# Cross-attention with a mixture-of-experts layer: setup reordered, half of the keys and all values projected inside the first attention steps

**Profiler page.** The page is one execution under the profiler, slowest core; times in us unless marked ns, Lnnn a source line. Parts: engine busy times, 40 slices in busy tenths (PEclk is TensorE's granted clock), DMA queues, the critical chain, the costliest instruction groups (busy, mean ns, idle before and its releaser), DMA issues.

```text
span 421.4 us, 7552 instructions
## 1 busy us (share of the span) xinstructions
PE 352.2 (84%) x2592; PEld 296.1 (70%) x2592; DVE 250.0 (59%) x789; ACT 171.6 (41%) x342; POOL 246.7 (59%) x202
## 2 busy tenths in 40 slices
PE   0778889989989898730399999999999999999950
PEld 0466566766667665330389899998989999898950
DVE  4956888898898989764133544354454434445320
ACT  2445557766766665412132323223232332324200
POOL 9515230001775777767004868778686877868484
PEclk9985999999999999755589999999999999999995
DMA  8997011211332221111501534628153462814132
GB/s 257 265 301 274 2 26 27 40 18 30 66 90 65 68 83 59 59 57 51 136 0 15 112 79 37 165 25 175 17 112 77 38 162 25 176 14 38 18 34 25
DMA packets 41921, 34.98 MB, mean 83 GB/s; under 512 B 9104, under 2 KB 38288, under 8 KB 41744
## 3 DMA queue, kind: packets, MB, share of 16 engines
q1 hardware_dynamic: 28320, 24.99, 21.0%
q0 software_dynamic: 13568, 9.58, 16.4%
HBM read 21.64 MB, written 17.73 MB: 93 GB/s over the span
## 4 chain that ended last, share of the span: by engine, by line
PE 63%; DVE 20%; POOL 6%; issue 5%; DMA 3%; ACT 2%; POOLq 0%; DVEq 0%; SPq 0%
PE bank L775 16%; PE bank L586 9%; PE bank L588 9%; PE bank L587 9%; PE bank L663 5%; DVE mneg L871 3%; POOL out L457 3%; PE bank L629 3%; PE bank L615 3%; POOL slots L408 3%; PE bank L748 2%; PE bank L642 2%; DVE rall L1007 2%; PE bank L643 1%; PE bank L653 1%
## 5 line engine op out<-in xcount | busy, mean ns | idle before, releaser
L457 POOL DMA_INDIRECT out<-ys,idx x80 | 124.7, 1558 | 70.7 <-DVE ys L1081 45.3
L1098 DVE TENSOR_TENSOR h<-sg,bank 128x384 f32<-128x384 f32 (+1 forms) x96 | 57.3, 597 | 86.7 <-PE bank L588 57.4
L575 ACT ACTIVATE sg<-bank 128x384 f32<-128x384 f32 (+1 forms) x96 | 50.6, 527 | 109.9 <-PE bank L588 108.5
L775 PE MATMUL bank<-w_raw,h 128*128 128x128 f32 x640 | 76.1, 276 | 1.9 <-DVE h L1098 0.9
L775 PEld LDWEIGHTS bank<-w_raw,h 128*128 128x128 f32 x640 | 74.3, 192 | 3.9 <-DVE h L1098 3.9
L408 POOL DMA_INDIRECT slots<-rall,slot x64 | 62.3, 974 | 18.4 <-issue 18.4
L586 PE MATMUL bank<-ex_hi,w_hi 128*128 128x384 f32 (+1 forms) x192 | 71.6, 373 | 0.0
L587 PE MATMUL bank<-ex_hi,w_lo 128*128 128x384 f32 (+1 forms) x192 | 69.4, 362 | 0.0
L588 PE MATMUL bank<-ex_lo,w_hi 128*128 128x384 f32 (+1 forms) x192 | 69.4, 361 | 0.0
L871 DVE TENSOR_REDUCE mneg<-bank 128x8 f32<-128x512 f32 x64 | 43.1, 686 | 2.5 <-PE bank L615 2.5
L403 POOL TENSOR_TENSOR rstd<-ve,half 128x2 f32<-128x2 f32 x16 | 11.4, 711 | 52.7 <-DVE ve L990 52.4
(11 more groups left out here) (120 smaller groups left out, 539.6 us busy)
## 6 DMA issues: line engine op xcount, KB each, us to landing
slots<-in_empty SPq DMA_DIRECT2D x8, 660.0 KB, 9.8
xl<-slots SPq DMA_DIRECT2D x8, 660.0 KB, 6.5
w_raw<-in_wgu SPq DMA_DIRECT2D x8, 512.0 KB, 3.6
X<-in_x SPq DMA_DIRECT2D x4, 512.0 KB, 7.8
w_raw<-in_wdn SPq DMA_DIRECT2D x8, 256.0 KB, 4.1
out<-X SPq DMA_DIRECT2D x16, 128.0 KB
out<-ys,idx POOLq DMA_INDIRECT x80, 3.3
ks<-kc SPq DMA_DIRECT2D x72, 16.0 KB
```

What stands on the lines that cost most here:

```text
L457: nc.gpsimd.indirect_dma_start(out=out[:, :], out_offset=bass.IndirectOffsetOnAxis(ap=IDX[v][:, j:j + 1], axis=0), in_=YS[n % 2][:, t, :], ...
L575: nc.scalar.activation(SG[m % 2][:, 0:nt * P], GATE_PS[m % 2][:, 0:nt * P], ACT.Silu).then_inc(sg_ready, 1)
L775: mm = nc.tensor.matmul(Y_PS[n % 2][:, t * D:(t + 1) * D], H[n % 2][:, f, t * P:(t + 1) * P], W_RAW[v][:, 2 * F + f * D:2 * F + (f + 1) * ...
L1098: nc.vector.tensor_tensor(H[n % 2][:, f, 0:nt * P], SG[m % 2][:, 0:nt * P], UP_PS[m % 2][:, 0:nt * P], ALU.mult).then_inc(h_ready, 1)
```

**Starting point.**

| what | before |
|---|---|
| time, median of 3 runs | 421.5 us (420.88 to 422.66) |
| profiled execution | 423.25 us, its span 421.4 us |
| PE busy | 352.2 us, 84% |
| DVE busy | 250.0 us, 59% |
| POOL busy | 246.7 us, 59% |
| ACT busy | 171.6 us, 41% |
| mean granted TensorE clock | 0.925 of full speed |

**Task.**

```python
x = x + attention(layernorm(x), ctx, mask, Wq, Wk, Wv, Wo)   # x (16,256,128), ctx (16,64,128)
    q = heads(H @ Wq) * 8 ** -0.5      # 16 heads of 8
    k = heads(T @ Wk)
    v = heads(T @ Wv)
    scores = q @ k + (1 - mask) * finfo.min
    out = softmax(scores) @ v @ Wo
x = x + moe(layernorm(x))              # 8 experts, top 2, capacity 640 for each of the two choices
    out += weight * ((silu(disp @ wi_gate) * (disp @ wi_up)) @ wo)
```

**Modification.** The loads are issued in another order and on two engines (SyncE and ScalarE), and the first two tiles of x have a load and a group of deviations of their own. The deviations are made in groups of 2, 6, 8, 8 and 8 tiles, the last three at the end of steps 0, 2 and 4. The mask is made with fewer operations. Step -1 now turns and projects the queries of batch 0, and projects the keys of batches 0 to 7. The keys of batches 8 to 15 are projected in step 0, the values of batches 0 to 7 in step 0 and of batches 8 to 15 in step 1, in part into the banks DEN_PS and M1. GpSimd's memsets have a new order.

```diff
+DEVIATIONS = [(0, 2), (2, 8), (8, 16), (16, 24), (24, 32)]
-        K_PS = [MX[0], MX[1], QP, DEN_PS]
+        K_PS = [MX[0], MX[1], DEN_PS, M1, DEN_PS, M1, DEN_PS, M1]
+        V_PS = [ST[0], ST[1], M1, M1]
...
 (SyncE)
+            sp.dma_start(X[:, 0:2, :], x_t[:, 0:2, :]).then_inc(x_first, 16)
             sp.dma_start(MASKI[:]...).then_inc(mask_in, 16)
-            sp.dma_start(CTX[:], ctx).then_inc(ctx_in, 16)
-            sp.dma_start(WQK[:, 0:D], wq).then_inc(wqk_in, 16)
-            sp.dma_start(WQK[:, D:], wk).then_inc(wqk_in, 16)
-            sp.dma_start(X[:, 0:8, :], x_t[:, 0:8, :]).then_inc(x_in[0], 16)
-            sp.dma_start(C[:], const).then_inc(const_in, 16)
-            sp.dma_start(WV[:], wv).then_inc(w_in, 16)
+            for h in range(2):
+                sp.dma_start(CTX[:, 8 * h:8 * h + 8, :], ctx[:, 8 * h:8 * h + 8, :]).then_inc(ctx_in[h], 16)
+            sp.dma_start(X[:, 2:8, :], x_t[:, 2:8, :]).then_inc(x_in[0], 16)
+            sp.dma_start(WV[:], wv).then_inc(wv_in, 16)
...
 (GpSimd, before its steps)
-            inverse_deviation(1, slice(0, 8))
-            pool.wait_ge(const_in, 16)
-            pool.wait_ge(k_used, 8)
+            inverse_deviation(1)
+            pool.wait_ge(k_used, 4)
             pool.wait_ge(ext_in, 64)
...
 (ScalarE, before its steps)
+            act.dma_start(C[:], const).then_inc(const_in, 16)
+            act.dma_start(WQK[:, 0:D], wq).then_inc(wqk_in, 16)
+            act.dma_start(WQK[:, D:], wk).then_inc(wqk_in, 16)
             nc.scalar.preload_act_table_set("natural_log_exp_and_others")
...
 (TensorE, in its steps)
+                if off == -1:
+                    pe.wait_ge(const_in, 16)
+                    turn_inputs(0)
+                    pe.wait_ge(wsplit, 2)
+                    project_queries(0)
+                    project_keys(0)
+                    project_keys(1)
+                    pe.wait_ge(pool_setup, 4)
+                    select(it, off, 0)
+                    project_keys(2)
+                    select(it, off, 1)
+                    project_keys(3)
+                    return
...
+                if has(it, off, 0):
+                    row_scores(it, off, 0)
+                if off == 0:
                     project_values(0)
                     project_values(1)
-                if has(it, off, 0):
-                    row_scores(it, off, 0)
...
+                if off == 0:
+                    project_keys(4)
+                if off == 1:
                     project_values(2)
...
+                if off == 0:
+                    project_keys(5)
...
+                if off == 0:
+                    project_keys(6)
+                    project_keys(7)
+                if off == 1:
+                    project_values(3)
+                    pe.wait_ge(v_used, 4)
...
 (VectorE, before its steps)
+            deviations(0)
+            dve.wait_ge(mask_in, 16)
+            nc.vector.tensor_reduce(ANY[:], MASKI[:], AX.X, ALU.max).then_inc(any_ready, 1)
             norm(0, 0)
+            dve.wait_ge(any_ready, 1)
+            drop_contexts(0)
+            nc.vector.tensor_scalar(ANYBIG[:], ANY[:], BIG, None, ALU.mult).then_inc(any_ready, 1)
+            rest_of_inputs(0)
+            dve.wait_ge(wsplit, 1)
+            nc.vector.tensor_tensor(WQK_LO[:], WQK[:], WQK_HI[:].bitcast(F32), ALU.subtract).then_inc(wsplit, 1)
+            rest_of_context(0)
+            drop_contexts(1)
+            rest_of_queries(0)
+            dve.wait_ge(any_ready, 2)
+            nc.vector.scalar_tensor_tensor(out=MASKF[:], in0=MASKI[:], scalar=-1.0, in1=ANYBIG[:].unsqueeze(2).to_broadcast([P, B, LK]),
+                                           op0=ALU.add, op1=ALU.mult).then_inc(maskf_ready, 1)
+            for n in range(4):
+                rest_of_keys(n)
+            rest_of_context(1)
+            deviations(1)
+            dve.wait_ge(pool_setup, 4)
...
 (VectorE, at the end of a step)
-                if isinstance(it, int) and -1 <= off < 2:
-
-                    q = off + 2
-                    statistics(8 * q, 8 * q + 8).then_inc(setup, 1)
-                    mean_and_variance(8 * q, 8 * q + 8, 2 * q + 6)
+                if off in (0, 2, 4):
+                    deviations(2 + off // 2)
```

More of the change, by code:

```diff
@@ L130, in program @@
         ANY = s1("any", [P, B])
+        ANYBIG = s1("anybig", [P, B])
         NW = D + GROUPS * 96
@@ L200, in program @@
         RANKS = DEN_PS[:, LQ:2 * LQ]
-        K_PS = [MX[0], MX[1], QP, DEN_PS]
+        K_PS = [MX[0], MX[1], DEN_PS, M1, DEN_PS, M1, DEN_PS, M1]
+        V_PS = [ST[0], ST[1], M1, M1]
         GATE_PS, UP_PS, TB, Y_PS = BANK[0:2], BANK[2:4], BANK[4:6], BANK[6:8]
-        const_in, mask_in, ctx_in, w_in = sem("const_in"), sem("mask_in"), sem("ctx_in"), sem("w_in")
+        const_in, mask_in, wv_in, w_in, x_first = sem("const_in"), sem("mask_in"), sem("wv_in"), sem("w_in"), sem("x_first")
+        ctx_in = [sem(f"ctx_in{h}") for h in range(2)]
+        any_ready, ctxm_ready, maskf_ready, ln1_step = sem("any_ready"), sem("ctxm_ready"), sem("maskf_ready"), sem("ln1_step")
+        ctx_hi_ready, ctx_lo_ready = sem("ctx_hi_ready"), sem("ctx_lo_ready")
         x_in = [sem(f"x_in{q}") for q in range(4)]
@@ L209, in program @@
         raw_in = [sem(f"raw_in{v}") for v in range(2)]
-        setup = sem("setup")
         wsplit = sem("wsplit")
-        ctx_split = sem("ctx_split")
         pool_setup = sem("pool_setup")
@@ L291, in _ @@
             sp.dma_start(GATE[:], gate).then_inc(w_in, 16)
-            sp.wait_ge(setup, 5)
-            sp.wait_ge(pool_setup, 1)
+            sp.wait_ge(maskf_ready, 1)
+            sp.wait_ge(pool_setup, 3)
             for g in range(GROUPS):
@@ L356, in _, with inverse_deviation @@
         def _(pool):
[L357 to L362, removed]
+            def inverse_deviation(g):
+                tiles = slice(*DEVIATIONS[g])
+                pool.wait_ge(ve_ready, g + 1)
+                nc.gpsimd.tensor_tensor(RSTD[:, tiles], VE[:, tiles], HALF[:, tiles], ALU.pow).then_inc(rstd_ready, 1)
             nc.gpsimd.memset(HALF[:], -0.5)
-            nc.gpsimd.memset(ONES[:], 1.0)
+            nc.gpsimd.memset(SEL_HI[:, :, 1, :].bitcast(F32), 0.0)
+            nc.gpsimd.memset(SEL_LO[:].bitcast(F32), 0.0)
             for v in range(2):
                 nc.gpsimd.memset(MNEG[v][:], 1.0)
+            nc.gpsimd.memset(ONES[:], 1.0)
             nc.gpsimd.memset(RALL[:, :, D:ROW], 0.0)
[L368 to L371, removed]
+            nc.gpsimd.memset(V2[:, 0:B // 2], 0.0).then_inc(pool_setup, 1)
+            pool.wait_ge(pool_setup, 1)
+            inverse_deviation(0)
             pool.wait_ge(const_in, 16)
@@ L377, in _ @@
             ins.then_inc(pool_setup, 1)
[L378 to L385, removed]
-            inverse_deviation(1, slice(0, 8))
-            pool.wait_ge(const_in, 16)
-            pool.wait_ge(k_used, 8)
+            pool.wait_ge(pool_setup, 2)
+            nc.gpsimd.memset(KC[ONE_ROW:, 0:KBUF, :, :], 1.0).then_inc(pool_setup, 1)
+            for v in range(2):
+                ins = nc.gpsimd.memset(QS[v][ONE_ROW:ONE_ROW + 1, :, :].bitcast(F32), 1.0)
+            ins.then_inc(pool_setup, 1)
+            pool.wait_ge(pool_setup, 4)
+            nc.gpsimd.memset(V2[:, B // 2:], 0.0).then_inc(v2_clear, 1)
+            inverse_deviation(1)
+            pool.wait_ge(k_used, 4)
             pool.wait_ge(ext_in, 64)
@@ L416, in step @@
                     spread_keys(off + 1)
-                if -1 <= off < 2:
-                    q = off + 2
-                    inverse_deviation(q + 1, slice(8 * q, 8 * q + 8))
+                if off == 0:
+                    nc.gpsimd.tensor_copy(TRI[:], C[:, C_TRI:C_TRI + P])
+                    nc.gpsimd.tensor_copy(SEEN[:], C[:, C_BASE:C_LIMIT])
+                    nc.gpsimd.tensor_copy(TRASH[:].rearrange("p t k -> p (t k)"), C[:, C_TRASH:C_TOKEN])
+                    nc.gpsimd.tensor_copy(RALL[:, :, D + 2], C[:, C_TOKEN:C_TOKEN + TILES]).then_inc(pool_setup, 1)
+                if off in (0, 2, 4):
+                    inverse_deviation(2 + off // 2)
                 first = sum(n for at, n in SENDS.items() if at < off)
@@ L467, in _, with keep_keys, keep_context @@
         def _(act):
+            act.dma_start(C[:], const).then_inc(const_in, 16)
+            act.dma_start(WQK[:, 0:D], wq).then_inc(wqk_in, 16)
+            act.dma_start(WQK[:, D:], wk).then_inc(wqk_in, 16)
             nc.scalar.preload_act_table_set("natural_log_exp_and_others")
+            def keep_keys(n):
+                g, half = n % 4, n // 4
+                act.wait_ge(k_full, n + 1)
+                nc.scalar.copy(KC[0:96, 8 * half:8 * half + 8, g, :].bitcast(F32R),
+                               K_PS[n][0:96, :].rearrange("p (b k) -> p b k", k=LK)).then_inc(k_hi, 1)
+            def keep_context(half):
+                b = slice(8 * half, 8 * half + 8)
+                act.wait_ge(ctxm_ready, half + 1)
```

(158 more changed lines are left out.)

**Effect.** Change in run time: +2.4%.

The changed kernel takes 432.3 us (median of 10 runs, 429.4 to 435.6) against 421.8 us: ratio 1.0244, 95% interval 1.0197 to 1.0291, so 2.4% slower. The ratios in this document leave out runs that lie over 1.5% above the fastest run of their kernel. The profiled execution has a span of 432.1 us against 421.4 us; it took 433.9 us, a little more than the median. The busy times hardly move, as the page after shows (share of the span in brackets): TensorE does 354.9 us of work instead of 352.2, VectorE 250.5 instead of 250.0. So little work was added; most of the 10.7 us between the spans are waiting and delay in series, and work done at a lower clock.

What follows compares the result with a forecast made beforehand. One chain between engines (mask, context, keys, normalisation, query projection, values) was taken to bound the first 50 us; 8.0 - 7.9 + 2.4 + 2.5 - 2.2 = 2.8 us gained gave 418.7 us, range 414.5 to 422.5 us.

Steps and rivals of the forecast that it cites:

- the forecast's other terms: First 50 us, without the deviations: 8.0 us gained at the start, 7.9 us of projections back, 2.4 and 2.5 us regained.
- the setup would give its first row scores 8.0 us earlier: Start of the kernel: first row scores at about 24.5 us instead of 32.47 us, 8.0 us gained.
- The waits named: Start: GpSimd waits for the second deviation group; four key remainders, rest of context and six statistics tiles precede it on VectorE.
- 7.9 us of projections come back: First two steps: TensorE gets the values, 5.3 us, and half of the keys, about 2.6 us; 7.9 us lost.
- idle time takes 2.4 us: First two steps: TensorE's idle time, 12.00 - 9.63 us, absorbs 2.4 us of the 7.9 us of projections.
- the way to the other side: First step stays at the lower clock, 2.5 us not gained, four key remainders in step 0 add 2.6 us: 423.8 us.
- denser work would hold the clock up: First two steps, granted clock 0.65 before: denser work holds the higher level longer, 2.5 us gained.
- one group of deviations stood on the chain before and two do after: Chain: one group of eight (2.2 us) before, two in steps 2 and 4 after; 2.2 us lost.
- the saved group shows in full: Deviations: the one group of eight on the chain before counts as 2.2 us against the two after.

**Why the prediction was wrong.**

Forecast was 418.7 us, 0.7% faster; measured was 432.3 us, 2.4% slower. The length of a step is here the time from the first transposes of the row maxima on TensorE in the step before (its mark) to those of its own.

The main cause is the new place of two groups of layer norm deviations, eight tiles each. They moved from the ends of steps -1 and 1 to the ends of steps 2 and 4. There each stands, 2.5 us long, before the next step's first row maxima on VectorE, and TensorE waits 2.0 us for those. Steps 3 and 5 grow from 7.9 to 12.6 us by it, 9.4 us together; with the two groups left out they took 7.9 us and the kernel 424.3 us. The move of the groups alone, made in the kernel before, made that one 1.5% slower (1.0% to 2.0%). About half of the cost is TensorE's clock, which fell in these waits from the 2.4 to the 1.2 GHz level: with matmuls that nobody needs put into the waits of steps 1, 3 and 5 the clock stayed at 1.00 in them, steps 3 and 5 took 10.3 us, and the kernel 427.0 us.

The groups are not the whole of the miss. With the groups back at their old places and all else of the change kept the kernel was 0.9% slower than before, where the forecast's other terms give a gain. By the forecast's terms (8.0 - 7.9 + 2.4 + 2.5, and 2.2 for the group that step 2 no longer has) the kernel should have been 7.2 us ahead at the end of step 2. It was 1.6 us behind. Of the 13.8 us between forecast and trace (2.8 us ahead against 11.0 us behind at step 15), 8.8 us are lost there, and 5.0 us in steps 3 and 5, for which 4.4 us were forecast and 9.4 us came.

Point by point:

- That the setup would give its first row scores 8.0 us earlier, at 24.5 us: in part. They came at 27.6 us instead of 32.5, 4.8 us earlier. The waits named (four key remainders, the rest of the context and six tiles of statistics ahead of GpSimd's spreading) were there. GpSimd was done with the first keys at 25.3 us, 0.8 us late. The larger miss is the normalisation of batch 1 beside GpSimd's spreading: 3.70 us for two instructions that take 0.61 us with GpSimd idle, with TensorE's stream waiting behind them. The Trainium skill, Advanced Engine Details and Errata, in Mode Summary under VectorE Performance Modes, says that VectorE's second port to SBUF is shared with GpSimd, and that GpSimd's instructions and those of VectorE in its two-port modes can block each other. The trace agrees that VectorE is slowed beside GpSimd, 3.70 against 0.61 us; that it is this port no run shows.
- That 7.9 us of projections come back, of which idle time takes 2.4 us: right that they come back, wrong in what they cost. From the first row scores to the end of step 2 the forecast had a net loss of 0.8 us (7.9 - 2.4 - 2.5 - 2.2); measured were 6.4 us. The lead of 4.8 us was 2.0 us at the mark of step 0, and gone in step 1. The sum took the projections as time of TensorE and put nothing for the remainders (the low parts) of the keys that VectorE has to make in step 0, except in the way to the other side. These push the group at the end of step 0 behind the row scores. It was over at 40.2 us in the kernel before, ahead of the row scores of batch 1 at 40.33 us; after, it ended at 41.7 us, behind the remainders of the last two keys (1.29 us), TensorE waited 2.40 us, and step 1 took 13.55 instead of 9.14 us. The filler matmuls took 1.55 us off this step, so about that much of it was clock. How the other 2.9 us divide between the group, the keys and the values was not taken apart, and their cause stays open.
- That denser work would hold the clock up, worth 2.5 us: right for the stretch from 30 to 42 us, and wrong around it. From 30 to 42 us the clock was 0.98 instead of 0.65. But it was 0.50 from 20.2 to 30.4 us, under the first row scores and most of the first values, again from 44.1 to 47.5 us in step 1, and from 66 to 90 us it was 0.77 and 0.79 instead of 1.00. The forecast looked at the clock only where the projections went, and not where the change makes TensorE wait.
- That one group of deviations stood on the chain before and two do after, at 2.2 us each, so 2.2 us net: this term failed in its size. The count was right, but it was of work only. In steps 3 and 5 the groups cost 4.7 us each, 9.4 us, of which 4.8 are VectorE's work in series and 4.6 the clock. The one saved gave 2.5 us: in the kernel before with its groups late, step 2 took 8.8 instead of 11.4 us, and its wait of 1.63 us had cost no clock. So by these numbers the net was 6.9 us.
- That the saved group shows in full: it does not in the changed kernel, whose step 2 got only 0.8 us shorter (10.53 us). The other 1.7 us (10.53 - 8.84) went to the last projection of values, which the change put into this step: 1.09 us of TensorE, and a wait of 0.85 us for the copy of its result.
- The way to the other side was given as a first step at the lower clock and 423.8 us. The kernel went that way, and 8.5 us further, in part by another road: the lower level ended at 30.4 us, before most of the first step, and came back in the third and the fifth.

**What to carry to other kernels.**

Preparation that is moved into a software pipeline has to go where the engine that does it has slack, and not to the end of its step when another engine's next bank waits for its first instruction there; a lump of 2.5 us in such a place costs all of its length. Work that is moved is to be put into the stream of every engine that has a part in it: here VectorE's remainders of the moved keys pushed a group that had been free behind the row scores. If the engine that waits is TensorE, count the wait twice: once for itself, and once for the lower clock that may follow it. To find such places, take a mark that each step has and compare the steps' lengths; totals of busy time showed nothing here.

**What the runs showed of the hardware.**

A wait of TensorE of 1.98 us between dense stretches was enough for the granted clock to fall to 0.50 for 6.8 us (64.6 to 71.4 us in the changed kernel), but not each time: a wait of 1.63 us in the kernel before and one of 1.98 us in step 3 of the kernel before with its groups late had no fall behind them. So within that last kernel one and the same group cost 2.4 us in step 3 and 3.8 us in step 5, and 4.7 us in the changed kernel. Where it fell, it fell inside the wait in steps 3 and 5 of the changed kernel, and 1.6 us after its end in step 1 (42.5 and about 44.1 us). The Trainium skill, TensorE: Matmul & The Clock Gate, Part 1, says that the throttled state is the default and that activity releases it; the traces agree in so far as filling the waits with useless matmuls kept the clock at 1.00 there and made the kernel 1.3% faster. Over the first 8 us, with no matmul yet, the profile gives a clock of 1.00 in both kernels, which does not fit a throttled default; no run here tells why.

The ten runs of the changed kernel lie in two bunches, five from 429.4 to 430.6 us with a mean clock of 0.924 to 0.930, and five from 434.0 to 435.6 us with 0.907 to 0.915. That fits with a clock that falls in one or two steps more in some runs, by 2.3 us each, but only one execution has a trace here, so it is argued and not shown. That execution, with 433.9 us and 0.910, is of the upper bunch; in the others steps 3 and 5 may have cost less than the 9.4 us read from it.
